# Attention on TensorE: two of four steps with the convolution as taps on ScalarE and GpSimd, and values centred by a product into their bank

**Profiler page.** One profiled execution on the slowest core, in us unless ns is written; L12 is line 12 of the kernel. 1 busy time (PEld: TensorE's weight loads), 2 busy tenths in 40 slices (PEclk: granted clock), 3 DMA queues, 4 the chain that ended last, 5 costly groups with the idle time before them and its releaser, 6 DMA issues.

```text
span 201.2 us, 4876 instructions
## 1 busy us (share of the span) xinstructions
PE 179.4 (89%) x1603; PEld 142.4 (71%) x1604; DVE 128.7 (64%) x479; ACT 107.2 (53%) x261; POOL 89.8 (45%) x129
## 2 busy tenths in 40 slices
PE   7999997999999989998999999977777999999900
PEld 3774444999999985665776885634356999999900
DVE  0967984453363286887999889988767777333300
ACT  2564872555565765422433586483735677666500
POOL 6084037777770683750000001776160577555550
PEclk9987999999999999999999999999799999999985
DMA  6999906467776533227999910111472322310000
GB/s 164 352 401 372 365 12 253 156 198 241 248 176 249 175 73 91 55 54 279 385 376 376 379 54 0 54 56 57 187 225 62 99 80 74 95 27 19 17 21 0
DMA packets 22428, 32.99 MB, mean 164 GB/s; under 512 B 2666, under 2 KB 13038, under 8 KB 22404
## 3 DMA queue, kind: packets, MB, share of 16 engines
q1 hardware_dynamic: 16224, 25.77, 36.3%
q0 software_dynamic: 2496, 4.70, 9.3%
q10 hardware_dynamic: 3684, 2.21, 3.9%
HBM read 11.38 MB, written 14.41 MB: 128 GB/s over the span
## 4 chain that ended last, share of the span: by engine, by line
PE 65%; DVE 15%; DMA 5%; issue 4%; SPq 3%; ACT 3%; POOL 1%; POOLq 1%; DVEq 0%
PE bank L1213 19%; PE bank L1200 5%; PE bank L1141 5%; PE bank L1202 5%; PE bank L1201 5%; PE bank L1151 3%; DMA ring<-table 2%; PE bank L1188 2%; PE bank L1283 2%; PE bank L1284 2%; PE bank L1285 2%; DVE inrow L771 2%; PE bank L1171 2%; PE bank L1354 2%; PE bank L1146 2%
## 5 line engine op out<-in xcount | busy, mean ns | idle before, releaser
L1213 PE MATMUL bank<-ring,act 128*128 128x128 f32 x304 | 42.1, 282 | 0.0
L1213 PEld LDWEIGHTS bank<-ring,act 128*128 128x128 f32 x304 | 36.9, 192 | 0.0
L429 POOL DMA_INDIRECT rows<-pay,pos x16 | 15.6, 973 | 45.0 <-DVE pos L796 41.0
L435 POOL DMA_INDIRECT out<-ybuf,ringX x23 | 24.2, 1050 | 20.5 <-DVE ybuf L898 14.9
L480 ACT ACTIVATE act<-bank 128x512 f32<-128x512 f32 x46 | 27.5, 598 | 9.8 <-PE bank L1202 8.3
L402 POOL DMA_INDIRECT ringX<-rows,idx x23 | 23.2, 1010 | 17.6 <-DVE idx L780 10.9
L882 DVE TENSOR_TENSOR xl<-bank,xh 128x128 f16<-128x128 f32 x46 | 13.2, 288 | 26.5 <-ACT xh L474 25.1
L1200 PE MATMUL bank<-xh,ring 128*128 128x128 f16 x152 | 27.4, 219 | 0.8 <-DVE ring L892 0.3
L1202 PE MATMUL bank<-xh,ring 128*128 128x128 f16 x152 | 27.4, 219 | 0.0
L1201 PE MATMUL bank<-xl,ring 128*128 128x128 f16 x152 | 27.4, 219 | 0.0
L474 ACT CAST xh<-bank 128x128 f16<-128x128 f32 x46 | 12.2, 265 | 24.7 <-PE bank L1188 24.7
(11 more groups left out here) (233 smaller groups left out, 413.0 us busy)
## 6 DMA issues: line engine op xcount, KB each, us to landing
rows<-padrow SPq DMA_DIRECT2D x4, 2128.0 KB, 16.2
ring<-table SPq DMA_DIRECT2D x14, 512.0 KB, 3.2
w1f<-w_in SPq DMA_DIRECT2D x4, 512.0 KB, 7.8
table<-w_in SPq DMA_DIRECT2D x4, 512.0 KB, 11.0
ringX<-rows SPq DMA_DIRECT2D x23, 66.5 KB, 1.9
sorted_y<-ybuf ACTq DMA_DIRECT2D x7, 192.0 KB, 3.3
x<-x_in SPq DMA_DIRECT2D x4, 256.0 KB, 5.3
rows<-xn SPq DMA_DIRECT2D x4, 256.0 KB, 5.4
```

The source lines that it names most:

```text
L429: nc.gpsimd.indirect_dma_start(out=rows1, out_offset=bass.IndirectOffsetOnAxis(ap=pos1[:, t:t + 1], axis=0), in_=pay[:, t, :], in_offset=N ...
L435: nc.gpsimd.indirect_dma_start(out=out, out_offset=bass.IndirectOffsetOnAxis(ap=ringX[:, n % RX, IDX:IDX + 1].bitcast(U32), axis=0), in_=y ...
L1213: last = nc.tensor.matmul(o, act[:, n % RING, c * P:(c + 1) * P], weights_of(n)[1][:, c * P:(c + 1) * P], start=False, stop=(c == HC - 1))
```

**Starting point.**

- median of 3 runs: 202.19 us (201.63 to 203.62)
- profiled execution: 203.02 us, span 201.2 us
- PE busy: 179.4 us (89%)
- DVE busy: 128.7 us (64%)
- ACT busy: 107.2 us (53%)
- POOL busy: 89.8 us (45%)
- chain that ended last: PE 65%, DVE 15%, DMA 5%, issue 4%
- ACT, 128x512 out of a bank (the activation of the mixture): 598 ns

**Task.**

```python
q, k, v = (LN(x) @ W.T for W in (Wq, Wk, Wv));  o_gate = LN(x) @ Wg.T      # 8 heads of 16
q, k = rope(q), rope(k)
kv, ksum, vsum = einsum('bshd,bshe->bhde', k, v), k.sum(1), v.sum(1)
num = einsum('bshd,bhde->bshe', q, kv) * scale + vsum
den = einsum('bshd,bhd->bsh', q, ksum) * scale + seq_len
conv = depthwise convolution of v along s, 5 taps, padding 2, plus bias
x = x + ((num / den + conv) * o_gate) @ Wo.T
```

**Patch.** Steps 1 and 2 no longer convolve on TensorE. Their values are formed once, transposed, in `mix(a)` (`values_across`, three products). ScalarE scales them by each tap into `cv` (middle tap) and `side` (four shifted taps), GpSimd adds the four to `cv`, and ScalarE copies `cv` back into `mix(a)` (`taps_into_mix`), on which the numerators then accumulate. Steps 0 and 3 keep the convolution on TensorE. In all four steps the values by rows are centred where they are formed: after the three float16 products of each 128-row block, a float32 product of the summed input with `wvneg` (the values' weights times -64/256) accumulates into the same bank. The mean rows, `vneg`, `kvc` and the two corrections in `mask_kv` go; `means` keeps the product that gives `vbias`. `queries` is split, its second half (`turned_queries`) coming after the turn of the reciprocals in steps 1 and 2. Loads and the place of the tap weights change slightly.

```diff
@@ -191,11 +191,14 @@
         wah, wal = sb("wah", [P, 5, P], F16), sb("wal", [P, 5, P], F16)
         cwh, cwl = sb("cwh", [P, TAPS, P], F16), sb("cwl", [P, TAPS, P], F16)
         lepe64 = sb("lepe64", [P, 1])
+        cv = sb("cv", [P, 2, SEQ])
+        side = w1f[:, EXPERTS // 2:, :].rearrange("p k (b s) -> p k b s", b=2)
+        SIDES = [k for k in range(TAPS) if k != TAPS // 2]
         xsum = [sb(f"xsum{a}", [P, 2]) for a in range(4)]
-        vneg, vbias = sb("vneg", [P, 2, 2, P]), sb("vbias", [P, 2, 2])
+        wvneg, vbias = sb("wvneg", [P, P]), sb("vbias", [P, 2, 2])
         gate = sb("gate", [P, 2, STEP])
         vrow = sb("vrow", [P, 4, P + 1])
-        kvc, kvm, ksm = sb("kvc", [P, 2, P]), sb("kvm", [P, 2, P]), sb("ksm", [P, 2, HEADS])
+        kvm, ksm = sb("kvm", [P, 2, P]), sb("ksm", [P, 2, HEADS])
         den, rden = sb("den", [P, 4, HEADS]), sb("rden", [P, 4, HEADS])
         rspread = sb("rspread", [P, 4 * HEADS, DK])
         qn, att = sb("qn", [P, STEP]), sb("att", [P, 2, SEQ])
...
@@ -419,6 +423,22 @@
             for t in range(NB // 2, NB):
                 sort_back(t, NT)
 
+            def convolve(a):
+
+                for i in range(len(SIDES)):
+                    pool.wait_ge(tap_ready, TAPS * (a - 1) + i + 2)
+                    if i:
+                        pool.wait_ge(conv_step, len(SIDES) * (a - 1) + i)
+                    nc.gpsimd.tensor_tensor(cv[:], cv[:], side[:, i, :, :], ALU.add).then_inc(conv_step, 1)
+
+            pool.wait_ge(w1_low, EXPERTS)
+            for i, k in enumerate(SIDES):
+                d = k - TAPS // 2
+                last = nc.gpsimd.memset(side[:, i, :, slice(0, -d) if d < 0 else slice(SEQ - d, SEQ)], 0.0)
+            last.then_inc(pool_step, 1)
+            pool.wait_ge(pool_step, 2)
+            for a in (1, 2):
+                convolve(a)
             pool.wait_ge(cleared, 16 * 5)
             for g, (t0, nb) in enumerate(GROUPS1):
                 pool.wait_ge(coef_ready, g + 2)
@@ -538,7 +558,8 @@
                 sc.wait_ge(attn_loaded, 64)
                 nc.scalar.activation(wah[:], wattn[:, 0:5, :], ACT.Copy, scale=WSCALE).then_inc(wah_ready, 1)
                 sc.wait_ge(convw_ready, 1)
-                nc.scalar.activation(lepe64[:], lepe_b[:], ACT.Copy, scale=WSCALE)
+                nc.scalar.activation(lepe64[:], lepe_b[:, 0:1], ACT.Copy, scale=WSCALE)
+                nc.scalar.activation(wvneg[:], wattn[:, 2, :], ACT.Copy, scale=-WSCALE / SEQ)
                 nc.scalar.activation(cwh[:], convw[:], ACT.Copy, scale=WSCALE).then_inc(wah_ready, 1)
 
@@ -567,10 +588,32 @@
                 sc.wait_ge(means_ready, a + 1)
                 if a > 1:
                     sc.wait_ge(gated_ready, a - 1)
-                nc.scalar.activation(vneg[:, a % 2, :, :], bank[0][:, 0:2 * P].rearrange("p (b d) -> p b d", b=2), ACT.Copy,
-                                     scale=-1.0 / SEQ)
-                nc.scalar.activation(vbias[:, a % 2, :], bank[0][:, 2 * P:2 * P + 2], ACT.Identity, scale=WSCALE / SEQ,
+                nc.scalar.activation(vbias[:, a % 2, :], bank[0][:, 0:2], ACT.Identity, scale=WSCALE / SEQ,
                                      bias=lepe64[:]).then_inc(means_copied, 1)
+
+            def across_mix(a):
+
+                return bank[4 + 3 * (a % 2)][:].rearrange("p (b s) -> p b s", b=2)
+
+            def middle_tap(a):
+
+                sc.wait_ge(vt_ready, a)
+                if a > 1:
+                    sc.wait_ge(conv_copied, a - 1)
+                nc.scalar.activation(cv[:], across_mix(a), ACT.Identity, scale=lepe_b[:, 1 + TAPS // 2:2 + TAPS // 2]).then_inc(tap_ready, 1)
+
+            def side_taps(a, *sides):
+
+                for i in sides:
+                    d = SIDES[i] - TAPS // 2
+                    own, shifted = (slice(-d, SEQ), slice(0, SEQ + d)) if d < 0 else (slice(0, SEQ - d), slice(d, SEQ))
+                    nc.scalar.activation(side[:, i, :, own], across_mix(a)[:, :, shifted], ACT.Identity,
+                                         scale=lepe_b[:, 1 + SIDES[i]:2 + SIDES[i]]).then_inc(tap_ready, 1)
+
+            def taps_into_mix(a):
+
+                sc.wait_ge(conv_step, len(SIDES) * a)
+                nc.scalar.activation(across_mix(a), cv[:], ACT.Copy).then_inc(conv_copied, 1)
 
             def payload(g, t0, t1):
 
@@ -626,21 +669,29 @@
             norm_attention(1)
             gates(0)
             means(1)
+            middle_tap(1)
+            side_taps(1, 0, 1, 2, 3)
             for a in range(2):
                 if a:
                     spread(a)
                     deviations(U_ATT + a + 2)
+                    taps_into_mix(1)
+                    middle_tap(2)
+                    side_taps(2, 0)
                     values(a + 1)
                 else:
                     values(a + 1)
                     spread(a)
                     deviations(U_ATT + a + 2)
                 normalize_attention(a + 2)
+                if a:
+                    side_taps(2, 1, 2, 3)
                 norm_attention(a + 2)
                 gates(a + 1)
                 if a == 0:
                     means(2)
             spread(2)
+            taps_into_mix(2)
             raw_copy(4, 0, 5)
             means(3)
             deviations(U_F1)
@@ -992,13 +1043,8 @@
             def mask_kv(a):
 
                 v.wait_ge(kv_ready, a + 1)
-                v.wait_ge(means_copied, a + 1)
                 kv = bank[6][:, 0:2 * (P + 1)].rearrange("p (b c) -> p b c", b=2)
-                for b in range(2):
-                    last = nc.vector.scalar_tensor_tensor(out=kvc[:, b, :], in0=vneg[:, a % 2, b, :], scalar=kv[:, b, P:P + 1],
-                                                          in1=kv[:, b, 0:P], op0=ALU.mult, op1=ALU.add)
-                link(last)
-                nc.vector.tensor_tensor(kvm[:], kvc[:], mask[:, None, :].to_broadcast([P, 2, P]), ALU.mult)
+                nc.vector.tensor_tensor(kvm[:], kv[:, :, 0:P], mask[:, None, :].to_broadcast([P, 2, P]), ALU.mult)
                 nc.vector.tensor_tensor(ksm[:], mask[:, None, 0:P:DK].to_broadcast([P, 2, HEADS]),
                                         kv[:, :, P:P + 1].to_broadcast([P, 2, HEADS]), ALU.mult).then_inc(kvm_ready, 1)
 
@@ -1268,13 +1314,15 @@
                 at = TAPS // 2 + (t % 2) * P
                 return half[a][:, t // 2, at:at + P]
 
-            def rows_of(b, w, a):
+            def rows_of(b, w, a, centred=False):
 
                 for t in range(4):
                     o = bank[b][:, t * P:(t + 1) * P]
                     nc.tensor.matmul(o, block_of(xah, a, t), wah[:, w, :], start=True, stop=False)
                     nc.tensor.matmul(o, block_of(xah, a, t), wal[:, w, :], start=False, stop=False)
-                    last = nc.tensor.matmul(o, block_of(xal, a, t), wah[:, w, :], start=False, stop=True)
+                    last = nc.tensor.matmul(o, block_of(xal, a, t), wah[:, w, :], start=False, stop=not centred)
+                    if centred:
+                        last = nc.tensor.matmul(o, xsum[a][:, t // 2:t // 2 + 1].to_broadcast([P, P]), wvneg[:], start=False, stop=True)
                 return last
 
             def columns_of(b, high, low, a, shift=0, start=True, stop=True):
@@ -1290,9 +1338,11 @@
 
             def queries(a):
                 pe.wait_ge(means_copied, a + 1)
+                columns_of(bank[0], wah[:, 0, :], wal[:, 0, :], a)
+
+            def turned_queries(a):
                 if a:
                     pe.wait_ge(gate_copied, a)
-                columns_of(bank[0], wah[:, 0, :], wal[:, 0, :], a)
                 columns_of(bank[1], wah[:, 1, :], wal[:, 1, :], a).then_inc(q_ready, 1)
 
             def keys(a):
@@ -1306,7 +1356,7 @@
                     pe.wait_ge(vrow_copied, a)
                 if a > 1:
                     pe.wait_ge(x_updated, a - 1)
-                rows_of(3, 2, a).then_inc(vrow_ready, 1)
+                rows_of(3, 2, a, centred=True).then_inc(vrow_ready, 1)
 
             def gates(a):
                 pe.wait_ge(q_used, a + 1)
@@ -1322,18 +1372,21 @@
                     pe.wait_ge(y_copied, NT)
                     pe.wait_ge(xl_ready, NT)
                 pe.wait_ge(xah_ready, a + 1)
-                for b in range(2):
-                    nc.tensor.matmul(bank[0][:, b * P:(b + 1) * P], xsum[a][:, b:b + 1].to_broadcast([P, P]), wattn[:, 2, :],
-                                     start=True, stop=True)
-                nc.tensor.matmul(bank[0][:, 2 * P:2 * P + 2], wattn[:, 2, :], xsum[a][:], start=True, stop=True
+                nc.tensor.matmul(bank[0][:, 0:2], wattn[:, 2, :], xsum[a][:], start=True, stop=True
                                  ).then_inc(means_ready, 1)
 
             def conv(a, *taps_now):
 
-                if a > 1:
-                    pe.wait_ge(gated_ready, a - 1)
+                if a == 3:
+                    pe.wait_ge(gated_ready, 2)
                 for k in taps_now:
```

(34 more changed lines are left out.)

**Effect.** Run time went up by 1.9%.

The changed kernel took 206.77 us in the median (205.76 to 209.31; two further executions took 205.51 and 208.71), the kernel before 202.03; the ratio is 1.0192, 95% interval 1.0123 to 1.0260: slower, and outside the forecast range of 199.2 to 204.4.

The account below looks back on a forecast made before the run. TensorE and VectorE in turn were taken to bound the attention steps, about 78 to 124 us. Terms of +1.0, -1.9, -0.9, +1.0 and perhaps +0.4 summed to -0.4 us, giving 201.8 us, range 199.2 to 204.4.

Parts of the forecast that it names:

- The slack of ScalarE and GpSimd holds their new work: Attention steps: ScalarE and GpSimd take on about 7 and 10 us of work, which their free time was to hold.
- The other side: Strongest way to a slower kernel: GpSimd's additions late or slowing VectorE, numerators held, TensorE gaps, about 205 us; over 1% slower 0.25.
- TensorE pays about 1.0 us up to the first turn of reciprocals: Chain up to the first turn of reciprocals: two centrings added less two mean rows dropped on TensorE, +1.0 us.
- VectorE saves 1.9 us in three steps, and 0.9 of waits for TensorE fall away: After that turn VectorE sets the pace: value corrections dropped three times, -1.9 us; waits for TensorE gone with the taps, -0.9.
- A copy ahead of the raw rows costs perhaps 0.4: ScalarE's new work: one copy standing ahead of the raw rows was to cost perhaps 0.4 us.
- The centring of step 3 stands in the chain, 1.0 us: Behind the logits, up to the scan, the chain is on TensorE; the centring of step 3 adds 1.0 us there.

**Why the prediction was wrong.**

The kernel became slower, against the forecast, mainly because GpSimd's additions hold VectorE, which sets the pace in these steps. While a 128x512 float32 addition ran on GpSimd, VectorE's normalised rows (`xn`) took 1.57 us in place of 0.60 and its rotated queries (`qr`) 1.62 in place of 0.69. The attention and the routing, from the first split of the turned rows (`xal`) to the third scan of the routing, took 2.76 us more than before; with the additions cut to one column, everything else left, both instructions returned to their old times, and 1.75 of the 2.76 us came back. Eight such additions put alone into the kernel before made the same stretch 5.1 us longer (ratio 1.0439, interval 1.0331 to 1.0548). The float32 products that centre the values cost at least as much, 2.47 us of this stretch when they were left out besides the additions, but the forecast had them in its sum, at 2.0 with the mean rows that they replace taken off.

**"The slack of ScalarE and GpSimd holds their new work": this step failed.** The prediction counted GpSimd's free time and found room for some 10 us. Room there was: the additions of step 1 ended at 94.81 us, the copy that waits for them began at 104.07. The cost fell on another engine. In the chain of waits VectorE's normalised rows stood from 106.15 to 107.35 us for nothing that the profile shows, and GpSimd's addition ended at 107.34. The instructions that lost time had two tiles of SBUF as inputs, or were the normalised rows, from SBUF to SBUF; two products of a bank with a table kept their 1.28 us. The Trainium skill, in "SBUF — State Buffer", section "Who interferes with whom", says that a VectorE instruction with two SBUF inputs contends with a GpSimd instruction that reads SBUF, and names a second kind, instructions in a two-port mode, for which whoever issues first has the port "for the whole instruction". The trace agrees: 0.69 to 1.62 us for the queries, which read two tiles, and an end of the stop within 0.01 us of the addition's end for the normalised rows, which read one. With that rule the prediction would have asked which of VectorE's instructions run beside the additions with two inputs in SBUF or as copies within SBUF, not how idle GpSimd was.

**The other side was named with half of the mechanism.** It was said that additions might run late or slow VectorE, so that the copy back holds the numerators, at about 205 us. VectorE was slowed; the copy back held nothing, since in step 1 it ended 3.7 us before the numerators began (104.65 and 108.34). They waited for the scaled queries, late by VectorE's own stops.

**"TensorE pays about 1.0 us up to the first turn of reciprocals" (their transposition on TensorE, step 0): right in size.** The scaled queries of step 0 came 0.99 us late. The residual rows, which lost 1.01 us to the additions, stood beside it and hid under it.

**"VectorE saves 1.9 us in three steps, and 0.9 of waits for TensorE fall away": too large.** The corrections did go, but in step 1 VectorE then waited 0.70 us for the turned rows. In steps 2 and 3 the saving showed, 0.65 and 0.71 us. Of the waits only 0.14 fell away. About 1.3 us of the sum were not there.

**"A copy ahead of the raw rows costs perhaps 0.4": about half of it.** VectorE's wait ahead of the first logits of the routing grew from 0.63 to 0.85 us.

**"The centring of step 3 stands in the chain, 1.0 us": right.** Between the output of step 1 and the first scan of the routing the changed kernel fell 1.28 us further behind, that copy on ScalarE included; with the centring left out, 0.22.

**TensorE's clock was left out.** The taps that the change takes from TensorE had filled its wait for the scaled queries: it was busy for 6.93 of the 7 us from 106 to 113 us before, for 4.13 after. Now it stood idle for 2.3 us at this place. In one profiled execution the granted clock was 0.80 over these 7 us, part of them at 1.2 GHz, and the stretch up to the third scan took 0.87 us more than in another in which it stayed at 1.00. With the centring left out the wait was 3.44 us and the clock 0.66, and what the centring had cost on the chain did not come back. But the clock stayed at 1.00 around a wait of 2.47 us at this place when additions and centring were both left out, and around one of 3.05 us when the additions were put into the kernel before: whether a wait costs the clock is not settled by its length. With idle products in the gap the clock was 1.00 in the profiled execution, but the times (205.39 against 206.77 us, intervals overlapping) don't show a gain.

**What stays open.** The trace accounts for 2.8 us, which lies inside the interval of the ratio (1.0123 to 1.0260, 2.5 to 5.3 us). The two executions compared differ by 1.57 us in all (204.59 and 203.02), because the part ahead of the attention was 1.41 us shorter in the changed one. How much of the difference of the medians beyond 2.8 us is the clock, and how much chance ahead of the attention, isn't settled: that first part ended between 76.6 and 79.8 us in the profiles, one for each kernel and two for the changed one. The clock fell behind the attention too: in the execution of 209.31 us the changed kernel was 3.63 us behind at the third scan and 6.26 at the end, the granted clock being 0.72 from 140 to 150 us and 0.84 from 150 to 160 (before: 0.83 and 1.00).

**What to carry to other kernels.**

Before work is given to an idle GpSimd, look at what VectorE does at that moment: by these runs, price each of its instructions with two inputs in SBUF, and each scaled copy within SBUF, at up to one whole GpSimd instruction more, and those that read a bank at nothing. Time on an idle engine is free only if it takes nothing from the engine that sets the pace. And before filler is taken from TensorE, see whether the chain ran through it: here the taps had filled a wait for VectorE, and taking them out left TensorE idle for 2.3 us, with a lower clock in one of two profiles.

**What the hardware showed that was not expected.**

- In the two sizes seen, the stop doesn't depend on the size of VectorE's instruction: one of four columns took 1.02 us in place of 0.16 beside the additions put into the kernel before, one of 512 columns 1.62 in place of 0.69 in the changed kernel.
- How much a series of VectorE's instructions loses to a series of additions differs: the four residual rows lost 1.01 us among four additions of the changed kernel, and 2.79 among the four that were added to the kernel before. Why is open.
- Not every instruction within SBUF stops: the statistics, which read one tile, took 0.87 us in the midst of the additions of the changed kernel (from 92.31 us, the additions running from 89.04 to 94.81), as before.
